# Local attention in a fused kernel: probabilities normalised before their transposes, and z made transposed

### What is the reference?

```python
for l in range(2):                       # one stack; x is [4, 1024, 128]
    q, k, v = split(shift_token(x) @ wqkv[l])          # 8 heads of 64
    q, k = rotary_xpos(l2norm(q) * qs, l2norm(k) * ks)
    sim = masked(q @ k.T)                # windows of 64 queries, 128 keys
    attn = softmax(sim)                  # exp(sim - max) / sum
    z = attn @ v
    x = x + z @ wo[l]
    h = layernorm(shift_token(x)) @ w1[l] + b1[l]
    x = x + (a * gelu(g)) @ w2[l] + b2[l]              # a, g = split(h)
```

### What was edited?

VectorE multiplies the eight heads' exponentials by the inverted sums in place (norm_probs) and the transposes of probabilities wait for that. The products with v have v as the stationary and the transposed probabilities as the moving operand, so z comes out transposed; the scaling of z, its transposes and the buffer z_n are gone. ScalarE copies k out ahead of the squares where k is 0 or 3, and copies v out one slot later, behind k. VectorE takes the row maximum ahead of the second rotation and the statistics of the hidden layer ahead of the first. The split of a new tile has a wait for each half in place of one for both.

```diff
 # TensorE
                 def turn_probs(v):
-                    pe.wait_ge(S["exp_done"], U + v + 1)
+                    pe.wait_ge(S["p_normed"], U + v + 1)
...
-                    for h in range(HEADS):
+                    for j in range(PAIRS):
                         for w in range(2):
-                            mm = pe.matmul(ps_z[W * w:W * w + W, DH * h:DH * h + DH],
-                                           probs_t[:, slot(h), W * w:W * w + W],
-                                           (v_mix, v_cur)[w][:, b, DH * h:DH * h + DH],
-                                           start=True, stop=True, skip_group_check=True)
+                            for r in range(2):
+                                h = 2 * j + r
+                                mm = pe.matmul(ps_z[W * r:W * r + W, P * j + W * w:P * j + W * w + W],
+                                               (v_mix, v_cur)[w][:, b, DH * h:DH * h + DH],
+                                               probs_t[:, slot(h), W * w:W * w + W],
+                                               start=True, stop=True, skip_group_check=True)
                     mm.then_inc(S["z_made"], 1)
-
-                def turn_z(v):
-                    pe.wait_ge(S["z_normed"], U + v + 1)
-                    for j in range(PAIRS):
-                        mm = pe.transpose(ps_z[:, P * j:P * j + P], z_n[:, 2 * j:2 * j + 2, :], ident[:])
-                    mm.then_inc(S["z_turned"], 1)
...
-                if unit(s - 3):
-                    turn_z(s - 3)
 # ScalarE
-                sc.copy(h_hi[0:W, par, :, 0:P], src[0:W])
+                sc.copy(h_hi[0:W, par, :, 0:P], src[0:W]).then_inc(S["h_hi"], 1)
...
                         act.wait_ge(S["max_ready"], U + v + 1)
+                        wait(act, S["p_hi_turned"], U + v)
...
                 def z_out(v):
-                    act.wait_ge(S["z_turned"], U + v + 1)
+                    act.wait_ge(S["z_made"], U + v + 1)
...
-                if unit(s):
+                late = k in (0, 3)
+                if unit(s) and not late:
                     square()
                 if unit(s - 2):
                     k_out(s - 2)
+                if unit(s) and late:
+                    square()
+                if unit(s - 1):
+                    v_out(s - 1)
                 if unit(s - 3):
                     p_out(s - 3)
...
-                if unit(s) and k == 0:
-                    v_out()
...
-                if unit(s) and k:
-                    v_out()
 # VectorE
-                    dve.wait_ge(S["h_hi"], N + m + 1)
+                    dve.wait_ge(S["h_hi"], 2 * (N + m) + 1)
                     v.tensor_tensor(h_lo[0:W, par, :, 0:P], src[0:W], h_hi[0:W, par, :, 0:P], ALU.subtract)
+                    dve.wait_ge(S["h_hi"], 2 * (N + m) + 2)
...
-                def norm_z(u):
-                    dve.wait_ge(S["z_made"], U + u + 1)
+                def norm_probs(u):
                     dve.wait_ge(S["inverted"], U + u + 1)
-                    wait(dve, S["z_turned"], U + u)
-                    r = rinv[:, :].rearrange("p (r j) -> p j r", r=2).unsqueeze(3)
-                    v.tensor_tensor(z_n[:, :, :].rearrange("p (j r) d -> p j r d", r=2),
-                                    ps_z[:, :].rearrange("p (j r d) -> p j r d", r=2, d=DH),
-                                    r.broadcast_to([P, PAIRS, 2, DH]), ALU.mult).then_inc(S["z_normed"], 1)
+                    v.tensor_tensor(probs[:, :, :], probs[:, :, :], rinv[:, :].unsqueeze(2).broadcast_to([P, HEADS, P]),
+                                    ALU.mult).then_inc(S["p_normed"], 1)
...
                     invert(s - 3)
+                    if k == 1:
+                        norm_probs(s - 3)
                 if unit(s - 2):
                     q_out(s - 2)
+                if unit(s - 3) and k != 1:
+                    norm_probs(s - 3)
+                if k == 0 and tile(i - 2):
+                    hidden_stats(i - 2)
                 if unit(s):
                     rotate_cos()
                 if unit(s - 4):
                     add_attention(s - 4)
-                if k == 0 and tile(i - 2):
-                    hidden_stats(i - 2)
+                if unit(s - 2):
+                    row_max(s - 2)
                 if unit(s):
                     rotate_sin()
-                if unit(s - 2):
-                    row_max(s - 2)
-                if unit(s - 3):
-                    norm_z(s - 3)
```

More of the change, by code:

```diff
@@ L119, in build_program @@
         rinv = sb("rinv", [P, HEADS], at=local)
-        z_n = sb("z_n", [P, HEADS, DH], at=local)
         z_t = sb("z_t", [P, PAIRS, P], at=local)
@@ L176, in build_program @@
             q_turned k_turned q_ready k_ready s_made max_ready exp_done inverted
-            p_lo_turned p_hi_turned pt_lo pt_hi v_made v_ready z_made z_normed z_turned z_ready
+            p_normed p_lo_turned p_hi_turned pt_lo pt_hi v_made v_ready z_made z_ready
             o_made y1_ready
@@ L508, in exponentials, with v_out @@
                         e.then_inc(S["exp_done"], 1)
[L510 to L515, removed]
+                def v_out(u):
+                    act.wait_ge(S["v_made"], U + u + 1)
+                    if u >= B:
+                        act.wait_ge(S["z_made"], U + u - B + 1)
+                        act.wait_ge(v_prev[u % B], 16 * ((NT - 1) * p + u // B))
+                    sc.copy(v_cur[:, u % B, :], ps_v[:, :]).then_inc(S["v_ready"], 1)
                 def hidden_out(m):
@@ L669, in invert @@
                     dve.wait_ge(S["exp_done"], U + u + 1)
-                    wait(dve, S["z_normed"], U + u)
+                    wait(dve, S["p_normed"], U + u)
                     v.reciprocal(rinv[:, :], rsum[:, u % 2, :]).then_inc(S["inverted"], 1)
```

### Where does the old version spend its time?

How to read it: one execution, slowest core, us unless ns; L and a number is a source line. 1 busy time by engine, 2 the same in 40 slices (tenths; PEclk the granted TensorE clock), 3 DMA queues, 4 the chain that set the end, 5 groups by cost and what they waited for, 6 DMA issues and landing times.

```text
span 2808.0 us, 70345 instructions
## 1 busy us (share of the span) xinstructions
PE 2519.3 (90%) x27016; PEld 2019.5 (72%) x27016; DVE 1923.3 (68%) x3380; ACT 1708.8 (61%) x4821; POOL 1174.1 (42%) x732
## 2 busy tenths in 40 slices
PE   6898999988789997999989998999968989999997
PEld 5677777777667776777767776777757777777775
DVE  7777777777566665666656765676667777777774
ACT  4767777776555554555545554555537777777775
POOL 7878777777410001000010000000069787777773
PEclk9999999999999999999999999999979999999999
DMA  5111111111200000000000000000001111111111
GB/s 129 31 32 32 29 34 31 29 32 32 48 13 9 4 4 14 9 4 7 1 14 9 7 4 10 9 8 7 1 10 35 31 33 28 33 33 33 39 39 25
DMA packets 82205, 65.29 MB, mean 23 GB/s; under 512 B 39389, under 2 KB 64777, under 8 KB 81929
## 3 DMA queue, kind: packets, MB, share of 16 engines
q1 hardware_dynamic: 81929, 61.57, 9.1%
HBM read 10.17 MB, written 2.10 MB: 4 GB/s over the span
## 4 chain that ended last, share of the span: by engine, by line
PE 68%; DVE 14%; issue 9%; ACT 7%; POOL 1%; DMA 1%; SPq 0%; DVEq 0%; POOLq 0%; ACTq 0%
PE ps_z L993 8%; PE ps_qk L960 7%; PE ps_v L979 5%; PE ps_z L344 4%; PE ps_qk L249 4%; PE ps_s L321 3%; PE ps_t L361 3%; PE ps_w L1018 3%; PE ps_z L295 3%; PE ps_v L249 3%; PE ps_w L1009 3%; DVE ca_nmax L1276 2%; PE ps_w L1023 2%; PE ps_t L331 2%; PE ps_t L979 2%
## 5 line engine op out<-in xcount | busy, mean ns | idle before, releaser
L853 POOL TENSOR_TENSOR rn<-ss,minus_half 128x16 f32<-128x16 f32 x128 | 377.5, 2949 | 140.0 <-DVE ss L702 137.0
L505 ACT ACTIVATE probs<-ps_s,nmax 128x128 f32<-128x128 f32 x1024 | 361.9, 374 | 87.6 <-DVE nmax L713 86.8
L1145 ACT COPY ca_pt<-ps_t 128x128 f32<-128x128 f32 (+3 forms) x384 | 163.5, 426 | 331.3 <-PE ps_t L979 331.2
L847 POOL TENSOR_TENSOR t<-t 128x1024 f32<-128x1024 f32 x128 | 304.2, 2377 | 19.6 <-DVE t L690 19.3
L993 PE MATMUL ps_z<-ca_pt,va 128*64 128x128 f32 x4608 | 307.2, 278 | 0.0
L960 PE MATMUL ps_qk<-qm 64*128 64x512 f32 (+2 forms) x1152 | 278.1, 367 | 5.8 <-ACT ca_p L1169 5.8
L1359 POOL TENSOR_SCALAR xn<-x,ca_mv,ca_rstd 128x128 f32<-128x128 f32 x24 | 18.7, 796 | 622.9 <-PE ps_qk L1034 622.9
L960 PE MATMUL ps_s<-qm 64*128 64x512 f32 (+2 forms) x1152 | 277.9, 366 | 0.0
L993 PEld LDWEIGHTS ps_z<-ca_pt,va 128*64 128x64 f32 x4608 | 246.3, 136 | 42.2 <-issue 37.5
L643 POOL TENSOR_TENSOR ln_ve<-ln_mv,eps_t 128x4 f32<-128x4 f32 x16 | 3.2, 203 | 628.8 <-DVE ln_mv L627 628.8
L1169 ACT ACTIVATE ca_p<-ps_qk,ca_nmax 128x128 f32<-128x128 f32 (+7 forms) x256 | 190.1, 743 | 114.7 <-DVE ca_nmax L1276 111.7
(11 more groups left out here) (196 smaller groups left out, 6767.1 us busy)
## 6 DMA issues: line engine op xcount, KB each, us to landing
v_mix<-v_cur SPq DMA_DIRECT2D x248, 128.0 KB, 2.3
m_cur<-m_sb SPq DMA_DIRECT2D x32, 256.0 KB, 2.5
h<-y SPq DMA_DIRECT2D x30, 128.0 KB
h<-y SPq DMA_DIRECT2D x30, 127.0 KB
result<-x SPq DMA_DIRECT2D x8, 256.0 KB, 2.6
x<-in_x_in SPq DMA_DIRECT2D x4, 448.0 KB, 7.0
cos_t<-in_rot_cos SPq DMA_DIRECT2D x2, 512.0 KB, 5.6
sin_t<-in_rot_sin SPq DMA_DIRECT2D x2, 512.0 KB, 7.0
```

The lines of the kernel that those rows point to most:

```text
L505: e = sc.activation(probs[:, h, :], ps_s[:, P * h:P * h + P], ACT.Exp, bias=nmax[:, v % 2, h:h + 1], accum_out=rsum[:, v % 2, h:h + 1])
L847: g.tensor_tensor(t1[:, s % 2, :, :, :], t1[:, s % 2, :, :, :], t2[:, :, :, :], ALU.add)\
L853: g.tensor_tensor(rn[:, :], ss[:, :], minus_half[:, :], ALU.pow).then_inc(S["powered"], 1)
L1145: sc.copy(ca_pt[:, i % 2, h, GROUP * g:k1, :], ps_t[:, 0:P * (k1 - GROUP * g)])\
```

### How long did it take before?

| | |
|---|---|
| median of 3 runs | 2806.05 us |
| profiled execution, its own time | 2809.8 us |
| its span | 2808.0 us |
| busy in the span: TensorE, VectorE, ScalarE, GpSimd | 90%, 68%, 61%, 42% |
| busy between 300 and 500 us (first stack): TensorE | 181.76 of 200 us |
| the same: VectorE, ScalarE, GpSimd | 145.06, 148.37, 146.79 us |
| granted TensorE clock between 300 and 500 us | 1.00 |

### What was predicted before the run?

The prediction took TensorE to bound the two stack stages and summed 2806 - 56 (transposes) - 18 (waits) + 8 (larger multiply) = 2740 us, with a range of 2695 to 2785 us.

### Did it help?

Faster: a run takes 0.78% less time than it did.

The changed kernel takes 2787.78 us (median of 4 runs, 2784.89 to 2791.44) beside 2807.89 us for the kernel before. The ratio is 0.9922, with a 95% interval of 0.9910 to 0.9934: 20 us faster, where 66 us were forecast.

What follows compares the result with a forecast made beforehand.

Steps and rivals of the forecast that it cites:

- 128 x 0.44 = 56 us: Four transposes of z removed from TensorE in each of 128 units, at 0.44 us on the chain: 56 us saved.
- I expect most of it hidden, and charge 5 to 10 us: VectorE's larger multiply of the probabilities, 0.53 us more each, mostly hidden; 5 to 10 us lost where q copy or transposes wait.
- VectorE's wait for z: In VectorE's queue, about 1.1 us each time disappears, bringing the sums of squares and next q copy forward.
- About 7 in 390, or 12 to 25 us over both stacks: TensorE's 20.4 us of waits for the q copy and h_lo shrink by a third, saving 12 to 25 us.
- The products with v with the sides exchanged: On TensorE, the two values products swap stationary and moving side at equal size, so their 1.15 us should stay.
- The strongest way to the other side: Scores and transposes wait 0.8 us per unit for VectorE's normalisation: 102 us lost, about 2834 us; slower by over 0.2%: 0.13.
- the orders' term: Shorter TensorE waits for the q copy and h_lo over both stacks, entered in the sum as 18 us saved.
- the transposes' and the multiply's terms: TensorE's removed transposes of z, 56 us saved, and VectorE's larger multiply, entered in the sum as 8 us lost.

### Why was the prediction wrong?

The direction was right; the time, 2787.78 us, lies just above the range of 2695 to 2785 us, and the gain is 20 us instead of 66. The kernel got only 20 us faster because the new orders (ScalarE's copies, VectorE's row maximum and statistics, the split's two waits) took 56 us off and the multiply of the probabilities put 43 us back on, while removing the transposes of z brought only 6 to 7 us. The runs that show it: the kernel before with the new orders alone is 56.5 us faster; the multiply added to that one costs 43.5 us; and from there to the change itself, where the transposes and the scaling of z go, 7.1 us come. These parts depend on each other: without the new orders the normalisation and the transposed z cost 65 us, with them 36 us.

- "128 x 0.44 = 56 us" for the transposes. This step failed. It read the 0.44 us off the chain and took TensorE for the bound throughout, so that work taken from it would shorten the kernel in full. Their removal, with the scaling of z, brought 7.1 us with the multiply in both kernels, and 6.3 us without it in both. The work went, but TensorE then waited: its waits between 300 and 680 us add up to 13.2 us with the new orders alone, and to 23.4 us in the change without its multiply, where it waits 7.2 us for h_lo (the low part of a new tile) and 3.9 us for the addition to y. Those 10.2 us in 380 us would be an estimated 37 us over both stacks (some 1,380 us), most of what is missing from the 56. In the change itself TensorE was busy for 183 of 200 us, as before (182). With the floor on the sums of squares (a VectorE operation that GpSimd holds up, see below) in a form that isn't held, in both kernels without the multiply, the same removal brought 18.5 us.
- "I expect most of it hidden, and charge 5 to 10 us" for the larger multiply. This step failed too. The multiply's duration was right (1.22 us), but not what waits behind it: the scaling of z had stood behind the row maximum and the second rotation, and the multiply stands ahead of both, which release the exponentials and GpSimd. Taking it out of the change saved 42.7 us, and adding it to the new orders alone cost 43.5 us. With it added, the exponentials waited 16.8 us for the row maximum instead of 7.6, and GpSimd 20.5 us for the second rotation instead of 13.1, in 360 us. TensorE's transposes, for which the prediction feared, waited only about 2 us for it. No run put the multiply elsewhere, so the part of its place in the 43 us, beside that of its length, is not shown by itself.
- VectorE's wait for z, 27.7 us in 390 us, "disappears" and brings the sums of squares forward. It does, but forward was not free. In the kernel before, the row maximum, the wait for z and its scaling kept the floor on the sums of squares mostly clear of GpSimd's addition of the rotated halves; in the change nothing stands between, the floor starts inside that addition in half of the slots, and it ends 0.03 us behind it. Between 300 and 680 us it took 0.18 us on average before and 1.0 us after, and in the slot with k = 0 it is 2.2 us, just ahead of the addition to y that TensorE waits for. The end of the wait for z is only a part of that: between 100 and 680 us the floor took 0.28 us where the wait was gone and the orders were the old ones, 0.69 us with the new orders and the wait kept, and 1.09 us with both changed. With the floor in a form that isn't held, and all else as changed, the kernel took 2770.03 us: about 20 us of the missing 46.
- "About 7 in 390, or 12 to 25 us over both stacks" for the waits on the q copy and h_lo. Too small: the new orders took 56 us off by themselves. The sum counts the split wait and the earlier copy of k, and has no term for the row maximum, although the exponentials waited 20.7 us for it in 390 us of the kernel before. With the row maximum put back behind the second rotation the changed kernel lost 51 us, more than half of the 85 us that it loses without all the new orders; the other orders were not tried one by one.
- The products with v with the sides exchanged cost the same, as forecast: 1.15 us on the chain in both kernels.
- The strongest way to the other side, with 2834 us, had scores and transposes wait for the normalisation in VectorE's order. With the new orders left out the kernel did get slower, 2875.41 us, 65 us more than before. But there the transposes waited 0.3 us in 380 us for the multiply, and the scores 17.3 us for the q copy (13.3 before), while the exponentials' wait for the row maximum grew from 19.3 to 35.4 us: VectorE's order was the right place to look, but the exponentials, which it did not name, were hit more than the two that it named. There the multiply is also held by GpSimd's addition in one slot of each tile (2.24 us instead of 1.22).

That the range was missed by only 3 us is luck: the orders' term was 38 us too small in gain, and that made up for 38 of the 84 us by which the transposes' and the multiply's terms were too favourable.

### What carries over to other kernels?

Price an operation by what stands behind it in its queue, not by its length alone: here the row maximum put behind a rotation of 1.3 us cost 51 us, a multiply of 1.22 us ahead of the row maximum cost 43 us, and the scaling of z with its four transposes, 1.1 us of work on two engines in each unit, cost 6 to 7 us in all. The share of an engine's busy time does not say that taking work from it shortens the kernel; ask which wait ends last once that work is gone.

### What did the runs show of the hardware?

A VectorE operation of 0.17 us on one SBUF source waits, inside its own duration, until a GpSimd addition on SBUF ends (2.39 us): in ten slots between 300 and 510 us of the changed kernel it ended 0.02 to 0.04 us behind the addition. The same operation with an accumulator output took 169 to 173 ns in all 128 slots.

The multiply with two SBUF sources is held as well, and holds GpSimd in turn: GpSimd's power that started during the held multiply of 2.24 us took 3.90 us, where its usual time is 2.91 us. But the hold is not always for a whole instruction. In the changed kernel a multiply that started 0.65 us into GpSimd's power was not held, and the power took its usual 2.92 us (timeline of the changed kernel):

```profile
502.90 2.92 POOL L847 TENSOR_TENSOR rn<-ss,minus_half 128x16 f32<-128x16 f32 x1
...
503.55 1.22 DVE L714 TENSOR_TENSOR probs<-probs,rinv 128x1024 f32<-128x1024 f32 x1
```

Nor did GpSimd's scaling of the hidden layer (0.8 us each, 128x128) hold the floor: in the kernel with the normalisation and the transposed z alone the floor started at 342.52 us inside one of these and took its 0.17 us.

The Trainium skill, "SBUF — State Buffer", section "SBUF: two separate sides", says that whichever of VectorE and GpSimd starts first keeps the SBUF port pair that they share for its whole instruction. For GpSimd's addition the trace agrees; for its power it does not, and there the measurement decides.
